# Per-edge frames of the second layer read by VectorE from PSUM instead of SBUF

**Profiler page.** The page is one execution under the profiler, slowest core; times in us unless marked ns, Lnnn a source line. Parts: engine busy times, 40 slices in busy tenths (PEclk is TensorE's granted clock), DMA queues, the critical chain, the costliest instruction groups (busy, mean ns, idle before and its releaser), DMA issues.

```text
span 4375.3 us, 77758 instructions
## 1 busy us (share of the span) xinstructions
PE 3602.0 (82%) x24746; PEld 2169.0 (50%) x24746; DVE 3227.2 (74%) x4478; ACT 2198.0 (50%) x6473; POOL 3187.1 (73%) x3143
## 2 busy tenths in 40 slices
PE   5888888888888888887099888888888888888885
PEld 3555555555555555554055444444444444444443
DVE  6666666666666666666888888888888888787887
ACT  2554555554554555554155555555555555555553
POOL 5777777777777777774377777777777777777772
PEclk8989989999989999998599999999999999999998
DMA  3111111111111111111411212121212121211112
GB/s 98 29 29 25 29 29 24 29 29 24 29 30 24 29 30 24 29 29 15 107 35 37 42 35 45 35 44 35 44 35 44 35 44 34 44 35 37 42 35 30
DMA packets 214486, 159.83 MB, mean 37 GB/s; under 512 B 124769, under 2 KB 188002, under 8 KB 213474
## 3 DMA queue, kind: packets, MB, share of 16 engines
q0 software_dynamic: 100352, 51.58, 8.4%
q1 hardware_dynamic: 84946, 90.16, 7.7%
q10 hardware_dynamic: 29170, 17.88, 1.5%
HBM read 148.94 MB, written 10.43 MB: 36 GB/s over the span
## 4 chain that ended last, share of the span: by engine, by line
POOL 68%; issue 24%; DVE 4%; PE 2%; DMA 1%; POOLq 1%; ACT 0%; DVEq 0%; SPq 0%; ACTq 0%
POOL rows L350 68%; PE red L655 1%; DMA rows<-x_rows,src 0%; POOLq L367 0%; PE wps L642 0%; DMA src<-in_src 0%; DVE prod L959 0%; DVE q L1008 0%; DVE t_b L883 0%; DVE work L864 0%; DVE work L1226 0%; DVE table L1224 0%; DVE node_a L1222 0%; DVE node_a L1227 0%; DVE table L1230 0%
## 5 line engine op out<-in xcount | busy, mean ns | idle before, releaser
L350 POOL DMA_INDIRECT rows<-x_rows,src x1568 | 1672.3, 1067 | 594.3 <-issue 557.6
L350 POOL DMA_INDIRECT rows<-in_x,src x1568 | 1513.9, 966 | 508.6 <-issue 498.5
L655 PE MATMUL red<-prod,ident 128*128 128x336 f32 (+2 forms) x6272 | 1753.7, 436 | 0.0
L655 PEld LDWEIGHTS red<-prod,ident 128*128 128x128 f32 x6272 | 1146.2, 193 | 654.2 <-issue 191.9
L635 PE MATMUL wps<-bias_parts,ones 64*128 64x448 bf16 (+1 forms) x2352 | 466.4, 393 | 703.3 <-DVE prod L953 335.1
L467 ACT ACTIVATE gap<-iota,slot_plan 128x128 bf16<-128x128 f32 x3136 | 953.7, 387 | 148.5 <-DVE t_b L1059 71.4
L959 DVE TENSOR_TENSOR prod<-wps,q 128x896 f32<-128x896 f32 x784 | 834.8, 1082 | 198.9 <-PE wps L642 175.7
L642 PE MATMUL wps<-w_sb,hidden 64*128 64x256 f32 (+1 forms) x4704 | 908.3, 488 | 0.0
L635 PEld LDWEIGHTS wps<-bias_parts,ones 64*128 64x128 bf16 x2352 | 114.6, 94 | 1256.9 <-DVE prod L959 531.9
L485 ACT ACTIVATE sums<-red 128x336 f32<-128x336 f32 (+2 forms) x392 | 169.0, 431 | 883.0 <-PE red L655 883.0
L990 DVE TENSOR_TENSOR t_a<-rows,geo 128x384 f32<-128x384 f32 x98 | 55.6, 567 | 677.0 <-DMA rows<-in_x,src 677.0
(11 more groups left out here) (122 smaller groups left out, 3072.2 us busy)
## 6 DMA issues: line engine op xcount, KB each, us to landing
mlp<-in_dist SPq DMA_DIRECT2D x196, 256.0 KB
mlp<-in_feat SPq DMA_DIRECT2D x98, 256.0 KB
rows<-in_x,src POOLq DMA_INDIRECT x1568
rows<-x_rows,src POOLq DMA_INDIRECT x1568
frames<-prod ACTq DMA_DIRECT2D x4, 1764.0 KB, 5.8
geo<-frames ACTq DMA_DIRECT2D x98, 72.0 KB, 1.9
src<-in_src SPq DMA_DIRECT2D x196, 8.0 KB
geo<-in_sh ACTq DMA_DIRECT2D x98, 32.0 KB, 1.7
```

Of the source, the lines that this page charges most:

```text
L350: nc.gpsimd.indirect_dma_start(out=rows[z][:, t, :], out_offset=None, in_=table_rows, in_offset=bass.IndirectOffsetOnAxis(ap=src_sb[z][:, ...
L655: ins = nc.tensor.matmul(red[:, bank * 512:bank * 512 + cols], ident[:], pr[:, i, :, a:b, :], start=(i == 0), stop=(i == MUL - 1))
```

**Old kernel.**

- median of 3 runs: 4384.73 us
- the profiled execution, its own time: 4377.07 us
- its span: 4375.3 us
- granted TensorE clock, mean of the span: 0.935
- busy: TensorE / VectorE / ScalarE / GpSimd: 82% / 74% / 50% / 73%
- chain of waits that ended last: GpSimd 68% (L350 alone), issue 24%
- granted clock and TensorE busy, 600 to 900 us (layer 1): 0.91, 250.58 us
- granted clock and TensorE busy, 3800 to 4100 us (layer 2): 0.99, 261.32 us
- copy on ScalarE, L444, 128x128 float32: mean 309 ns
- gathers of layer 1, L350, x1568: mean 966 ns
- gathers of layer 2, L350, x1568: mean 1067 ns

**Reference program.**

```python
h = relu(dist[:, None] @ w1 + b1)                 # one number per edge
R = h @ w2 + b2                                   # 384 weights per edge
Y = spherical_harmonics(rel_vec)                  # direction of the edge
Fj = features[src]                                # gathered rows, 32 floats
for i, (mo, lo) in enumerate(RS):                 # outputs: scalars, vectors
    for j, (mi, li) in enumerate(RS):             # inputs: scalars, vectors
        for k, lf in enumerate(range(abs(lo - li), lo + li + 1)):
            acc = acc + NORM[i] * einsum('euv,ef,evi,ofi->euo', Rb[..., k], Yf, Fb, C)
out = zeros.at[dst].add(msg)
x = layernorm(x + out)
```

**Modification.** In layer 2 ScalarE copies each chunk's frames (128 x 144 float32) from `geo_sb` into a half of the bank `hps`. The projection and the turning back read that copy. The load into `geo_sb` now waits for the copy of the earlier frames instead of the turning back, and the copy waits for the load and for the turning back of the chunk before in the same half. Layer 1 is as it was.

```diff
--- before.py
+++ after.py
@@ -165,6 +165,7 @@
 
         wps = psum("wps", [P, 4 * 512])
         hps = psum("hps", [P, SET])
+        geo_ps = [hps[:, z * TILES * GEO[1]:(z + 1) * TILES * GEO[1]] for z in range(RING)]
         acc = psum("acc", [P, 512])
         red = psum("red", [P, BANKS * 512])
 
@@ -214,6 +215,7 @@
                 self.rows_copied = ring("rows_copied")
                 self.q_completed = ring("q_completed")
                 self.geo_used = ring("geo_used")
+                self.geo_copied = ring("geo_copied")
                 self.hidden_summed = ring("hidden_summed", 2)
                 self.hidden_ready = ring("hidden_ready", 2)
                 self.weights_ready = ring("weights_ready", HALVES[n])
@@ -422,13 +424,20 @@
             def load_geo(n, k, z, r):
 
                 s = layers[n]
-                act.wait_ge(s.geo_used[z], r)
+                act.wait_ge(s.geo_used[z] if n == 0 else s.geo_copied[z], r)
                 if n == 0:
                     act.dma_start(geo_sb[z][:, 0:TILES * GEO[0]], sh[bass.ds(k, 1)].rearrange("k p c -> p (k c)")
                                   ).then_inc(s.geo_loaded[z], 16)
                 else:
                     act.dma_start(geo_sb[z][:], frame_dram[:, bass.ds(k * (TILES * GEO[1]), TILES * GEO[1])]
                                   ).then_inc(s.geo_loaded[z], 16)
+
+            def copy_geo(z, r):
+
+                s = layers[1]
+                act.wait_ge(s.geo_loaded[z], r * 16 + 16)
+                act.wait_ge(s.geo_used[z], r)
+                nc.scalar.activation(geo_ps[z], geo_sb[z][:], ACT.Copy).then_inc(s.geo_copied[z], 1)
 
             def copy_rows(n, i, z, r):
 
@@ -525,6 +534,7 @@
                     else:
                         if not last:
                             hide(n, z, r + 1, 0)
+                            copy_geo(z, r + 1)
                             hide(n, z, r + 1, 1)
                         if not tail:
                             copy_sums(n, z1, r1, 0)
@@ -543,6 +553,9 @@
                     act.wait_ge(s.counts_reset, j + 1)
                     for z in range(RING):
                         load_geo(n, z, z, r0)
+                    if n == 1:
+                        for z in range(RING):
+                            copy_geo(z, r0)
                     for z in range(RING):
                         for half in range(2):
                             hide(n, z, r0, half)
@@ -922,7 +935,7 @@
 
             def frames(z):
 
-                return geo_sb[z][:].rearrange("p (t f m) -> p t f m", t=TILES, m=3)
+                return geo_ps[z].rearrange("p (t f m) -> p t f m", t=TILES, m=3)
 
             def sums_of(n, z, half=0):
                 return sums_by_half(n, z)[:, half].rearrange("p t (a o) -> p t a o", o=MUL)
@@ -983,7 +996,10 @@
             def project(n, i, z, r, st):
 
                 s = layers[n]
-                dve.wait_ge(s.geo_loaded[z], r * 16 + 16)
+                if n == 0:
+                    dve.wait_ge(s.geo_loaded[z], r * 16 + 16)
+                else:
+                    dve.wait_ge(s.geo_copied[z], r + 1)
                 dve.wait_ge(s.rows_gathered[z], i * (16 * TILES) + 16 * TILES)
                 v_ = rows[z][:, :, MUL:FEAT]
                 if n == 0:
@@ -1153,6 +1169,7 @@
                     sum_tiles(1, z1, r1, st)
 
             def prologue1(r, st):
+                dve.wait_ge(layers[1].geo_copied[1], r + 1)
                 for z in range(RING):
                     st.need(project(1, 0, z, r, st))
                     project_sum(1, z)
```

**Forecast.** GpSimd's gathers were taken to bound layer 2: 1.80 us per chunk off, some 0.2 given back, 1.6 saved times 97 chunks, 155 us, giving 4230 us; no range was stated, but rivals stood at about 4300 and 4395 us.

**Outcome.** Change in run time: -3.8%.

The kernel with the change takes 4218.06 us (median of 4 runs, 4216.32 to 4220.31), beside 4383.09 us for the kernel before on the same chip (4 runs, 4380.19 to 4387.03). The ratio is 0.9623, 95% interval 0.9607 to 0.964: 165 us less, 1.68 us for each of the 98 chunks of layer 2.

The account below looks back on a forecast made before the run.

Parts of the forecast that it names:

- The cause: Layer 2: a VectorE instruction with both operands in SBUF holds a gather up; one with an operand in PSUM does not.
- GpSimd sets the pace of layer 2: GpSimd's gathers, with gaps of 0.30 us, set the pace; VectorE waits 2.13 us per chunk for gathered rows.
- 1.80 us of hold-up less per chunk: Layer 2 gathers: 0.61 us beside the turning back plus 1.19 us beside the projection taken off.
- the shorter hold-ups unchanged: Layer 2 gathers: shorter hold-ups by the remaining SBUF pairs on VectorE stay; no size given.
- 0.2 us given back by three engines that come level: Layer 2: GpSimd 20.3, VectorE 20.0 and TensorE 19.3 us nearly level; coupling gives back some 0.2 us per chunk.
- the reading from PSUM: VectorE in layer 2: PSUM access adds a little to its 20.0 us per chunk; no size given.
- ScalarE's copy: ScalarE in layer 2: the copy costs an estimated 0.35 us, in an engine half idle.
- Its wait for the turning back: ScalarE's wait for the turning back at the load goes; no size given.
- The strongest rival: Layer 2: hold-up goes by VectorE's length, nothing freed; copy delays VectorE 0.1 us per chunk: 4395 us; no chance given.
- The second rival: TensorE in layer 2: clock falls from 0.99; at 0.91 a chunk takes 21.2 us, program about 4300; no chance given.

**Why the prediction was right, and which terms were off.**

**The cause.** A VectorE instruction that reads both its inputs from SBUF holds up an indirect gather that GpSimd begins meanwhile; one that reads an input from PSUM doesn't. The two instructions that read the frames are the projection of the gathered vectors (L994 before, L1010 after) and the turning back of the message (L1121, L1137). With the frames in PSUM, the gathers of layer 2 fell from a mean of 1067 to 961 ns, 165 us in all, and the kernel from 4383.1 to 4218.1 us. With the same copies and waits but the copy in a second SBUF buffer the kernel took 4372.7 us beside 4372.0 before: nothing gained. The Trainium skill, "SBUF — State Buffer", section "Who interferes with whom", says that a VectorE instruction with two SBUF inputs contends with a GpSimd instruction that reads SBUF, and that on trn2 a `tensor_reduce` never contends. The traces agree on both: 0.94 us grew to 2.13 us beside a `tensor_tensor` of two SBUF inputs, and no reduction held up a gather. The same section infers that descriptor generation isn't stalled by `tensor_tensor`; for these indirect gathers, whose row numbers lie in SBUF (`src_sb`), the measurement here is the other way, and it decides.

**GpSimd sets the pace of layer 2.** The prediction took the gathers, which follow each other with gaps of 0.30 us, as what a chunk waits for. That was borne out: 165 us off the gathers' busy time came with 165 us off the kernel (160 us between the two profiled executions), and VectorE's wait for rows fell from 2.13 to 0.56 us per chunk.

**The sum.** Forecast were 1.80 us of hold-up less per chunk, the shorter hold-ups unchanged, and 0.2 us given back by three engines that come level: 1.6 us net, 155 us, 4230 us. Measured were 1.68 us per chunk, 165 us over 98 chunks. All three terms were off by 0.2 to 0.3 us; that they nearly cancelled, and left the forecast 12 us from the measured time, was in part luck:

- The two instructions held up gathers by 0.83 + 0.68 = 1.51 us per chunk, not 1.80. The 1.80 was read from one chunk, in which the turning back cost 0.61 us and the projection 1.19 us; over 89 chunks the turning back cost more, 0.83 us on average, and the projection held up a gather in 54 only, so that it cost 0.68 us.
- The hold-ups by the other SBUF pairs were to stay, and fell from 0.45 to 0.25 us. In the trace after, fewer of these short instructions lie where a gather begins; no run shows why they fall so.
- The 0.2 us of coupling did not show: 1.51 + 0.20 = 1.71 us of hold-up gone, and the time from one projection to the next fell by as much, from 22.16 to 20.44 us in steady running. VectorE still waited 0.56 us per chunk for rows, so the gathers still came last. Nor did the reading from PSUM lengthen VectorE's work, for which a little had been allowed: 1350 ns after 1364 and 1344 ns after 1345.

**ScalarE's copy.** The prediction put it at an estimated 0.35 us in an engine with idle time. It took 272 ns and lies off the path: with the copy made for the first two chunks only, the kernel took 4221.8 us beside 4372.0 before, a ratio of 0.9656; with the copy it was 0.9623, on another chip. The groups of ScalarE after the change, from 2200 to 4150 us (busy us, mean ns | idle before):

```profile
L476 ACT ACTIVATE gap<-iota,slot_plan 128x128 bf16<-128x128 f32 x1536 | 459.1, 387 | 6.9
...
L440 ACT ACTIVATE hps<-geo 128x144 f32<-128x144 f32 x96 | 26.1, 272 | 0.0
```

Its wait for the turning back went, 69.1 us of idle time before the distances (`gap`) falling to 6.9 us. By itself that was worth nothing: with the copy in a second SBUF buffer that idle time was 6.4 us too, and the kernel took 4372.7 us beside 4372.0 before.

**The other side.** The strongest rival was that a hold-up goes by the length of VectorE's instruction, whatever its operands; the kernel would then have taken 4395 us. It falls by two runs beside the kernel before at 4372.0 us. With only the projection reading PSUM, 4305.1 us, its hold-ups went and those of the equally long turning back stayed (0.77 us per chunk); with only the turning back reading PSUM, 4273.2 us, it was the reverse (projection 0.61 us). The second rival, that TensorE's granted clock falls from 0.99 to the 0.91 of layer 1 and the program takes about 4300 us, did not come true either: from 3800 to 4100 us it stayed at 0.99, with TensorE busy 284 us of 300 where it had been 261.

**What to carry to other kernels.**

Where GpSimd's indirect gathers set the pace, look for gathers longer than their median and ask which VectorE instruction ended just before they did; if it has two SBUF inputs, put one of them into PSUM, when a bank is free and the engine that copies it has idle time. Here a copy of 272 ns per chunk bought 1.68 us. A length that an instruction costs another engine is to be averaged over many periods: it depends on which began first by a few hundredths of a microsecond. Moving an operand can pay in an engine that doesn't touch it, while the instruction that reads it stays as long as it was.

**What the runs showed of the hardware that was not expected.**

- Which of the two gives way is decided by which begins first. In the kernel before, a gather that began up to 0.04 us after the projection took 0.94 us, and the projection gave up to 0.07 us (1.43 for 1.36 us); one that began 0.06 us after it took 2.11 us. Thus 0.02 us of timing are worth 1.17 us to GpSimd, and the price is lopsided: VectorE never waited for a gather's whole 0.94 us. From 2300 to 4200 us this had no exception: each of the 352 gathers held up in the kernel before had begun at least 0.046 us after the instruction with two SBUF inputs that held it, and none that began later than that, with more than 0.15 us of the instruction to go, got by.
- A held-up gather ended 0.82 us after the VectorE instruction had ended, whatever the instruction: 7.43 and 8.25 us past 3000 for the turning back, 20.20 and 21.02 for the projection before the change. A gather already 0.26 us old when such an instruction began (L980, which takes the last part of the messages, at 3014.16 us; the gather at 3013.90) stayed at 0.94 us.
- The Trainium skill, "SBUF — State Buffer", section "SBUF: two separate sides", says that whoever begins first gets the shared ports for the whole instruction and the other fully blocks. For a VectorE instruction that began first the traces agree (the gather ended 0.82 us after it). For a gather that began first they don't, and the measurement decides: VectorE waited 0.07 us at most.
